# A macaron layer with two expert stages: the first stage scatters with an add at the destination, and ScalarE weighs the down product

## The chip, the cores and the metric

The kernel runs on one core of a Trainium2 chip. The metric is the time of one execution on the device in microseconds (us), the median of three runs. A profile is of one execution by the hardware profiler; its times are read in us from the first instruction of the program.

The engines are TensorE (PE, with its weight loads as PEld), VectorE (DVE), ScalarE (ACT), GpSimd (POOL) and SyncE (SP), which issues most of the DMAs. GpSimd issues the indirect DMAs.

## The reference

The input x has 2 x 2048 tokens of 1024 values in f32. A token names 4 of 32 experts, with 4 weights that sum to one. Three residual steps follow each other:

```python
x = x + 0.5 * ffn(layernorm(x))
x = x + attn(layernorm(x))
x = x + 0.5 * ffn(layernorm(x))     # the same weights, experts and token weights

def ffn(h):                         # rows sorted by expert, one product for each expert
    g = h[tok_sorted] @ gate[e].T   # 1024 -> 512
    u = h[tok_sorted] @ up[e].T     # 1024 -> 512
    o = (silu(g) * u) @ down[e].T   # 512 -> 1024
    o = o * weight_sorted
    return zeros.at[tok_sorted].add(o)
```

The attention part is no part of the change.

## The kernel before

**Stages.** `build` (line 168) runs `moe("m1", ...)`, two attention passes and `moe("m2", ...)`. The first expert stage begins with `routing`: it sorts the (token, expert) pairs into tiles of 128 slots of one expert each, merges a token's repeated experts, writes the normalized rows to DRAM (`normalized_rows`), and copies x to `after_first_moe`, the target that the stage adds to. A slot that no pair fills has weight 0 and, in column 1 of `slot_rows`, a row index beyond the target, so that the scatter leaves it out. An expert has some 4 tiles, rarely 5; the tiles of an expert stand together.

**One tile.** 128 rows of x are gathered by GpSimd (four indirect DMAs of 1 KB a row), turned by VectorE, and split into a high part (ScalarE, `m_x_hi`) and a low part (VectorE, `m_x_lo`). Every product runs in three passes (high x high, high x low, low x high; lines 77 to 79). TensorE computes gate (`ps_g`) and up (`ps_u`), ScalarE the silu and VectorE the product `m_mid`; TensorE transposes the middle (line 830), ScalarE and VectorE split it (`m_m_hi`, `m_m_lo`), and TensorE computes down (`ps_o`, 128 x 1024, two banks of PSUM).

**TensorE's order** (`tile`, line 813) is a pipeline over tiles: up of tile t, down of tile t-1, the transposes of tile t, gate of tile t+1. Down waits for `added` of tile t-2, since `ps_o` exists once.

**Adding to the target.** GpSimd loads the 128 target rows of the tile (`load_sums`, line 743) to `sums`; VectorE computes `sums = ps_o * weight + sums` (`accumulate`, line 960); GpSimd stores the rows (`scatter`, line 750) and waits until they have landed, since the next tile's load may read the same rows. `sums` exists once, and so load, accumulate and scatter of one tile come after those of the tile before. GpSimd's order for a tile t (`step`, line 759) is: the gathers of tile t+3, the scatter of tile t-1 with its landing, the load of tile t.

**Weights.** An expert's three matrices (2 MB each) are loaded by SP in natural order (`load_nat`), turned by VectorE in 4 pieces (`turn`, line 907) and split into high parts (ScalarE, `hi`, line 857) and low parts (VectorE, `lo`, line 930). Gate and down share the natural buffer and the turned buffer (`nat_gd`, `turned_gd`). In the first stage the turned down matrix is also stored to DRAM (line 701), for the second stage; until that store has landed (`down_moved`, line 918) the next gate matrix cannot be turned.

**The order on VectorE** is written out by hand (`tile`, line 966), with four tables that say which tiles are an expert's first (HERE), second (AFTER) and last (LATE), or the only one (ALONE). For a tile n: the low part of x of tile n+1; in an expert's second tile the next gate matrix is turned; in its last tile the low parts of the next gate matrix; then `m_mid`; in the last tile the low parts of up, in the first tile the turning of the next up; then `accumulate(n - 1)`; in the first tile the low parts of down; then `m_m_lo`; the turning of x of tile n+2; in the last tile the turning of the next down matrix.

**The order on ScalarE** (`tile`, line 870): the high part of x of tile n+1; the silu; in the last tile the high parts of the next gate and up; the wait for the down product of tile n-1; in the first tile the high parts of down; then `m_m_hi`.

Of the kernel before, what the change touches and what calls it, by code (L numbers as in the profile page):

```python
# [19 lines left out]
I32 = mybir.dt.int32  # L20
ALU = mybir.AluOpType
ACT = mybir.ActivationFunctionType
# [17 lines left out]
DN = 2 * IB  # L40
OLD = 99
GONE = 64
NOWHERE = 8192
SWITCH_AT = 32
EPS = 1e-5
Q = 32
# [89 lines left out]
class Program:  # L136
# [31 lines left out]
    def build(self):  # L168
        nc = self.nc
        with self.phase() as ctx:  # L170
            self.held, = self.sems(ctx, "all", "held")
            dram = lambda name, shape: nc.dram_tensor(name, shape, F32).ap()
            self.xn = dram("normalized_rows", (N, D))
            self.x1 = dram("after_first_moe", (N, D))
            self.attn = dram("attention_weights", (NT, P, HEADS * P))
            self.turned_down = dram("turned_down_weights", (E, P, 8 * BANK))
            self.out_rows = self.out.rearrange("b s h -> (b s) h")

            self.ident = self.sb(ctx, "ident", [P, P])
            self.slot_rows = self.sb(ctx, "slot_rows", [P, TILES + 1, 2], I32)  # L180
            self.slot_w = self.sb(ctx, "slot_weight", [P, TILES])
            self.x_rows_at = self.sb(ctx, "x_rows_at", [P, 4, TILES + 1], I32)


            tables = self.sb(ctx, "tile_tables", [2 * SWITCH_AT + 1, 2 * (TILES + 1)], I32)
            self.expert = tables[0:1, 0:TILES]
            self.used_tiles = tables[0:1, TILES:TILES + 1]
            self.tables = [tables[k * SWITCH_AT:k * SWITCH_AT + 1, :] for k in (1, 2)]
            self.moe("m1", self.x1, self.routing)
            self.scores_pass()  # L190
            self.values_pass()
            self.moe("m2", self.out_rows)


    def routing(self, load_ahead):
# [4 lines left out]
        with self.phase() as ctx:  # L200
# [6 lines left out]
            iota_t = sb("iota_t", [P, TILES])  # L207
            iota_ei = sb("iota_ei", [P, E], I32)
            iota_ri = sb("iota_ri", [P, P], I32)
            iota_ti = sb("iota_ti", [P, TILES], I32)  # L210
            tok_i = sb("tok_i", [P, AC], I32)
            tok_w = sb("tok_w", [P, AC, 2])
# [71 lines left out]
            @block.sync  # L284
            def _(sp):
                for h in range(2):
                    sp.dma_start(idx[h][:], idx_rows[h]).then_inc(ld[2 * h], 16)
                    sp.dma_start(wts[h][:], w_rows[h]).then_inc(ld[2 * h + 1], 16)
                for g in range(RING):
                    sp.dma_start(x_rows[g][:], x_groups[g]).then_inc(rows_in[g], 16)  # L290
                load_ahead(sp)
                sp.dma_start(self.x1, x_flat).then_inc(x_copied, 16)
                for g in range(GROUPS):
                    sp.wait_ge(scaled, (g + 1) * GT)
                    sp.dma_start(xn_groups[g], x_rows[g % RING][:]).then_inc(rows_stored[g % RING], 16)
                    if g + RING < GROUPS:
                        sp.wait_ge(rows_stored[g % RING], 16)
                        sp.dma_start(x_rows[g % RING][:], x_groups[g + RING]).then_inc(rows_in[g % RING], 16)
                for b in range(RING):
                    sp.wait_ge(rows_stored[b], GROUPS // RING * 16)  # L300
                sp.wait_ge(x_copied, 16)

            @block.scalar
            def _(act):
# [38 lines left out]
            @block.gpsimd  # L343
            def _(pool):
                nc.gpsimd.iota(iota_ei[:], pattern=[[1, E]], base=0, channel_multiplier=0).then_inc(iotas, 1)
                nc.gpsimd.iota(iota_ri[:], pattern=[[1, P]], base=0, channel_multiplier=0).then_inc(iotas, 1)
                nc.gpsimd.iota(iota_ti[:], pattern=[[1, TILES]], base=0, channel_multiplier=0).then_inc(iotas, 1)
                nc.gpsimd.iota(tok_i[:], pattern=[[1, NT], [0, TOPK]], base=0,
                               channel_multiplier=NT).then_inc(iotas, 1)
                nc.gpsimd.memset(ones[:], 1.0).then_inc(zeroed, 1)  # L350
                nc.gpsimd.memset(self.ident[:], 0.0).then_inc(zeroed, 1)
                nc.gpsimd.memset(before[:], 1.0).then_inc(zeroed, 1)
                nc.gpsimd.memset(keep[:], 1.0).then_inc(zeroed, 1)
                nc.gpsimd.memset(final[:], 1.0).then_inc(zeroed, 1)
                pool.wait_ge(zeroed, 5)
                nc.gpsimd.affine_select(out=final[:], in_=final[:], compare_op=ALU.is_ge, fill=0.0,
                                        base=1 - P, pattern=[[0, TOPK]], channel_multiplier=1).then_inc(consts, 1)
                nc.gpsimd.affine_select(out=self.ident[:], in_=self.ident[:], compare_op=ALU.not_equal, fill=1.0,
                                        base=0, pattern=[[-1, P]], channel_multiplier=1).then_inc(consts, 1)

                nc.gpsimd.affine_select(out=before[:], in_=before[:], compare_op=ALU.is_ge, fill=0.0,
                                        base=-1, pattern=[[1, P]], channel_multiplier=-1).then_inc(consts, 1)
                nc.gpsimd.memset(keep[:, :, 0:1], 0.0).then_inc(consts, 1)
                nc.gpsimd.memset(xtok_w[:, 0:1], float(N)).then_inc(consts, 1)

            @block.vector
            def _(dve):
# [3 lines left out]
                    ins.then_inc(step, 1)  # L371
                    dve.wait_ge(step, iv[0])

                dve.wait_ge(iotas, 4)
                for f, i in ((iota_e, iota_ei), (iota_r, iota_ri), (iota_t, iota_ti)):
                    link(nc.vector.tensor_copy(f[:], i[:]))
                link(nc.vector.tensor_scalar(tok_w[:, :, 0], tok_i[:], 1.0, None, ALU.add))
                for q in ld:
# [159 lines left out]
                        last = nc.vector.tensor_scalar(self.x_rows_at[a * Q:(a + 1) * Q, b, :], quads[b * Q:(b + 1) * Q, :],  # L538
                                                       4.0, float(a), ALU.mult, ALU.add)
                link(last)  # L540
                link(nc.vector.tensor_scalar(empty[:], found, 0.0, float(NOWHERE), ALU.is_equal, ALU.mult))
                link(nc.vector.scalar_tensor_tensor(self.slot_rows[:, 0:TILES, 1], found, -1.0, empty[:], ALU.add,
                                                    ALU.add))
                link(nc.vector.tensor_scalar(self.slot_rows[:, TILES:, :], self.slot_rows[:, 0:1, :], 0, None,
# [31 lines left out]
    def moe(self, name, target, routing=None):  # L576

        nc = self.nc
        with self.phase() as ctx:
# [6 lines left out]
            down_d = self.down.rearrange("e (b s) (a i) -> e a s b i", s=Q, a=4)  # L586
            GATE, UP, DOWN = range(3)
            keeps, kept = routing is not None, routing is None
            nat_gd = sb("nat_gate_down", [P, UNIT])
            nat_u = sb("nat_up", [P, UNIT])  # L590
            nat = (nat_gd, nat_u, nat_gd)
# [138 lines left out]
            def _(pool):  # L730
# [19 lines left out]
                def scatter(n):  # L750
# [3 lines left out]
                        bounds_check=N - 1, oob_is_err=False).then_inc(stored, 16)  # L754
                    self.hold(pool, stored, (n + 1) * 16)

                used = used_count(pool)

                def step(t, ahead=True):

                    def body():
                        if ahead:
                            gather(At(t.n + 3, None, 1 - t.par))
                        scatter(t.n - 1)
                        load_sums(t)

                    when(pool, used > t.n, body, lambda: when(pool, used > t.n - 1, lambda: scatter(t.n - 1)))

                gather(At.const(0), True)
                gather(At.const(1), True)  # L770
                load_sums(At.const(0))
                gather(At.const(2))
                gather(At.const(3))
                step(At.const(1))
                pairs(pool, 2, TILES - 3, step)
                step(At.const(TILES - 2), False)
                step(At.const(TILES - 1), False)
                when(pool, used > TILES - 1, lambda: scatter(TILES - 1))

            @block.tensor  # L780
            def _(pe):
# [74 lines left out]
            def _(act):  # L856
                def hi(kind, e):
                    if kept and kind == DOWN:
                        act.wait_ge(down_moved, e * 16 + 16)
                    for i in range(PAIRS):  # L860
                        if keeps or kind != DOWN:
                            act.wait_ge(turned_done[kind], e * PAIRS + (i + 1))
                        nc.scalar.copy(w_hi[:, block_of(kind, i), :].rearrange("p k w -> p (k w)"),  # L863
                                       turned_pair(kind, i)).then_inc(hi_done[kind], 1)

                def x_parts(t):
                    act.wait_ge(xt_done, t.n + 1)
                    nc.scalar.copy(x_hi[:, t.par * DB:(t.par + 1) * DB, :], xt[:]).then_inc(xhi_done, 1)  # L868

                def tile(t, last=False):  # L870
# [14 lines left out]
                    if first:  # L885
                        hi(DOWN, 0)
                    else:
                        found(act, LATE, t.n, next_parts)
                        act.wait_ge(down_done, t.n)
                        found(act, HERE, t.n, lambda e: hi(DOWN, e))  # L890
                    act.wait_ge(mt_done, t.n + 1)
                    nc.scalar.copy(m_hi[:].rearrange("p k t -> p (k t)"), ps_m[:]).then_inc(mhi_done, 1)  # L892
# [8 lines left out]

                while_used(act, used, 3, TILES - 2, tile)
                when(act, used > TILES - 2, lambda: tile(At.const(TILES - 1), last=True))

            @block.vector
            def _(dve):
# [59 lines left out]
                def tile(n, last=False):  # L966
# [10 lines left out]
                    if first:  # L977
                        turn(DOWN, 0)
                        turn(UP, 1)
                        lo(DOWN, 0)  # L980
                    else:
                        found(dve, LATE, n, lambda e: lo(UP, e))
                        found(dve, HERE, n, lambda e: turn(UP, e + 1))
                        accumulate(n - 1)
                        found(dve, HERE, n, lambda e: lo(DOWN, e))
                    dve.wait_ge(mhi_done, n + 1)
                    nc.vector.tensor_tensor(m_lo[:].rearrange("p k t -> p (k t)"), ps_m[:],  # L987
# [24 lines left out]
                with dve.Fori(1, TILES - 1) as n:  # L1012
                    when(dve, used > n - 1, lambda: tile(n))
                when(dve, used > TILES - 2, lambda: tile(TILES - 1, last=True))
                when(dve, used > TILES - 1, lambda: accumulate(TILES - 1))

    def split_weights(self, name, parts, before=None):

# [686 lines left out]
```

## Time and profile before

| | us |
|---|---|
| median of 3 runs | 7307.21 (7303.32 to 7309.35) |
| the profiled execution | 7309.61 |
| its span, first to last instruction | 7307.9 |

| engine | busy us | share of the span | instructions |
|---|---|---|---|
| PE | 6804.5 | 93% | 32880 |
| PEld | 5419.1 | 74% | 32881 |
| DVE | 4245.4 | 58% | 5789 |
| ACT | 2310.5 | 32% | 3591 |
| POOL | 1856.2 | 25% | 2164 |

The mean granted clock of TensorE is 0.971 of its full speed. The routing lasts to some 194 us, the first expert stage to about 2740, the second runs from about 4950 to the end. A row of a time line has the start, the duration, the engine, the line, the instruction with its tiles (out<-in), the number of merged instructions, and in brackets the idle time of the engine before it with what ended it. `m_` stands ahead of the names of both expert stages. In the first, `m_sums` is loaded from `after_first_moe`, in the second from `out_dram`.

### The profile page before, as it was taken

What the parts mean: (1) busy time and instruction counts of PE and PEld (TensorE: products, weight loads), DVE (VectorE), ACT (ScalarE), POOL (GpSimd) and SP (SyncE); (2) the same over time, 40 slices, a digit from 0 to 9 for tenths busy, and PEclk for the clock granted to TensorE, in tenths of its full rate; (3) what the DMA queues carried; (4) which work ended last, traced back from release to release, by engine and by line L of the source; (5) the groups of instructions that cost most, each with busy time, mean ns of one, the idle gap of its engine ahead of it and who ended that gap; (6) DMA issues with size and microseconds to landing.
All of it is one profiled execution on the core that took longest, in us unless ns stands there. A gap on an engine that the chain in (4) does not pass through costs nothing. (4 is left out here: it accounts for less than half of the span.)

```text
span 7307.9 us, 118786 instructions
## 1 busy us (share of the span) xinstructions
PE 6804.5 (93%) x32880; PEld 5419.1 (74%) x32881; DVE 4245.4 (58%) x5789; ACT 2310.5 (32%) x3591; POOL 1856.2 (25%) x2164
## 2 busy tenths in 40 slices
PE   4799999999999996999997999997999999999998
PEld 2677777777777775888886777775888888888886
DVE  8665565556556555666664333435656565656554
ACT  6222222222222223555554222222322222322222
POOL 0333333333333330000000000003343433343433
PEclk9899999999999998999998999998999999999999
DMA  8877777777878852111112222227666666666664
GB/s 294 188 185 187 189 187 190 185 176 184 198 181 195 191 156 78 46 49 46 46 43 94 110 104 103 103 95 183 179 169 182 172 178 168 170 180 181 178 179 128
DMA packets 608793, 1105.31 MB, mean 151 GB/s; under 512 B 45538, under 2 KB 447458, under 8 KB 596192
## 3 DMA queue, kind: packets, MB, share of 16 engines
q1 hardware_dynamic: 462432, 663.04, 36.9%
q0 software_dynamic: 127872, 408.00, 18.5%
q10 hardware_dynamic: 18432, 33.56, 1.2%
q8 instruction: 29, 0.48, 0.0%
q14 instruction: 28, 0.23, 0.0%
HBM read 825.51 MB, written 306.18 MB: 155 GB/s over the span
## 5 line engine op out<-in xcount | busy, mean ns | idle before, releaser
L739 POOL DMA_INDIRECT m_xg<-normalized_rows,m_x_at x1080 | 1136.7, 1053 | 474.5 <-issue 246.2
L77 PE MATMUL m_ps_g<-m_w_hi,m_x_hi 128*128 128x512 f32 x2112 | 881.9, 418 | 94.4 <-DVE m_x_lo L957 80.6
L78 PE MATMUL m_ps_g<-m_w_lo,m_x_hi 128*128 128x512 f32 x2112 | 856.5, 406 | 0.0
L77 PE MATMUL m_ps_o<-m_w_hi,m_m_hi 128*128 128x512 f32 x2112 | 839.9, 398 | 16.9 <-DVE m_m_lo L987 11.5
L79 PE MATMUL m_ps_g<-m_w_hi,m_x_lo 128*128 128x512 f32 x2112 | 853.1, 404 | 0.0
L963 DVE SCALAR_TENSOR_TENSOR m_sums<-m_ps_o,slot_weight,m_sums 128x1024 f32<-128x1024 f32 x264 | 336.2, 1274 | 883.6 <-DMA m_sums<-after_first_moe,m_sums_at 495.9
L79 PE MATMUL m_ps_o<-m_w_hi,m_m_lo 128*128 128x512 f32 x2112 | 839.3, 397 | 0.0
L78 PE MATMUL m_ps_o<-m_w_lo,m_m_hi 128*128 128x512 f32 x2112 | 838.6, 397 | 0.0
L79 PE MATMUL m_ps_u<-m_w_hi,m_x_lo 128*128 128x512 f32 x2112 | 837.5, 397 | 0.0
L77 PE MATMUL m_ps_u<-m_w_hi,m_x_hi 128*128 128x512 f32 x2112 | 837.0, 396 | 0.0
L78 PE MATMUL m_ps_u<-m_w_lo,m_x_hi 128*128 128x512 f32 x2112 | 836.8, 396 | 0.0
L863 ACT CAST m_w_hi<-m_turned_gate_down 128x1024 fp32r<-128x1024 f32 x512 | 499.6, 1047 | 762.7 <-PE m_ps_o L79 671.4
L735 POOL COPY m_x_at<-x_rows_at 128x4 int32 (+1 forms) x270 | 85.7, 317 | 2430.9 <-POOLq L161 2182.6
L868 ACT CAST m_x_hi<-m_xt 128x1024 fp32r<-128x1024 f32 x268 | 281.5, 1050 | 1197.6 <-DVE m_xt L946 1197.6
L892 ACT CAST m_m_hi<-m_ps_m 128x512 fp32r<-128x512 f32 x266 | 155.4, 584 | 1542.2 <-PE m_ps_m L830 1542.2
L934 DVE TENSOR_TENSOR m_w_lo<-m_turned_gate_down,m_w_hi 128x1024 fp32r<-128x1024 f32 x512 | 592.3, 1220 | 81.1 <-ACT m_w_hi L863 81.1
L77 PEld LDWEIGHTS m_ps_g<-m_w_hi,m_x_hi 128*128 128x128 f32 x2112 | 411.7, 195 | 201.3 <-DVE m_x_lo L957 81.6
L928 DVE STREAM_TRANSPOSE m_turned_gate_down<-m_nat_gate_down 128x1024 f32<-128x1024 f32 x392 | 451.7, 1210 | 183.7 <-DMA turned_down_weights<-m_turned_gate_down 162.7
L957 DVE TENSOR_TENSOR m_x_lo<-m_xt,m_x_hi 128x1024 f32 (+1 forms) x268 | 327.2, 1221 | 356.0 <-ACT m_x_hi L868 353.7
L79 PEld LDWEIGHTS m_ps_g<-m_w_hi,m_x_lo 128*128 128x128 f32 x2112 | 409.4, 194 | 100.7
L77 PEld LDWEIGHTS m_ps_o<-m_w_hi,m_m_hi 128*128 128x128 f32 x2112 | 398.6, 189 | 115.0 <-DVE m_w_lo L934 12.3
L78 PEld LDWEIGHTS m_ps_g<-m_w_lo,m_x_hi 128*128 128x128 f32 x2112 | 411.2, 195 | 87.4
(264 smaller groups left out, 12163.8 us busy)
## 6 DMA issues: line engine op xcount, KB each, us to landing
m_nat_gate_down<-n_L_ffn_gate_weight_dram SPq DMA_DIRECT2D x264, 512.0 KB, 11.6
m_nat_up<-in_L_ffn_up_weight_dram SPq DMA_DIRECT2D x264, 512.0 KB, 14.5
m_nat_gate_down<-n_L_ffn_down_weight_dram SPq DMA_DIRECT2D x128, 512.0 KB, 13.9
turned_down_weights<-m_turned_gate_down SPq DMA_DIRECT2D x32, 2048.0 KB, 20.3
m_turned_gate_down<-turned_down_weights SPq DMA_DIRECT2D x32, 2048.0 KB, 8.6
attention_weights<-s_prob_t ACTq DMA_DIRECT2D x128, 256.0 KB, 2.4
v_prob_t<-attention_weights SPq DMA_DIRECT2D x32, 1024.0 KB, 5.8
m_xg<-normalized_rows,m_x_at POOLq DMA_INDIRECT x1080
```

The costliest lines, as they stand in the source:

```text
L77: nc.tensor.matmul(out, x_hi, w_hi, start=start, stop=False)
L78: nc.tensor.matmul(out, x_hi, w_lo, start=False, stop=False)
L79: return nc.tensor.matmul(out, x_lo, w_hi, start=False, stop=stop)
L735: nc.gpsimd.tensor_copy(x_at[t.par][:], self.x_rows_at[:, :, bass.ds(t.n, 1)].rearrange("p b o -> p (b o)")).then_inc(x_at_set, 1)
L739: nc.gpsimd.indirect_dma_start(xg[:, t.par, b * 256:(b + 1) * 256], None, self.xn.rearrange("n (a h) -> (n a) h", a=4), bass.IndirectOffse ...
L863: nc.scalar.copy(w_hi[:, block_of(kind, i), :].rearrange("p k w -> p (k w)"), turned_pair(kind, i)).then_inc(hi_done[kind], 1)
L868: nc.scalar.copy(x_hi[:, t.par * DB:(t.par + 1) * DB, :], xt[:]).then_inc(xhi_done, 1)
L892: nc.scalar.copy(m_hi[:].rearrange("p k t -> p (k t)"), ps_m[:]).then_inc(mhi_done, 1)
L928: nc.vector.transpose(dst, src).then_inc(turned_done[kind], 1)
L934: nc.vector.tensor_tensor(w_lo[:, block_of(kind, i), :].rearrange("p k w -> p (k w)"), turned_pair(kind, i), hi.bitcast(F32), ALU.subtract ...
L957: nc.vector.tensor_tensor(x_lo[:, at, :], xt[:], x_hi[:, at, :].bitcast(F32), ALU.subtract).then_inc(xlo_done, 1)
L963: nc.vector.scalar_tensor_tensor(sums[:], ps_o[:], self.slot_w[:, bass.ds(n, 1)], sums[:], ALU.mult, ALU.add).then_inc(added, 1)
```

## The change

The target of the first expert stage gets 128 spare rows behind its 4096, filled with the first 128 rows of x by one more DMA of the routing on SP's queue. An unused slot of partition p points to row 4096 + p. In the first stage GpSimd no longer loads the target's rows; `sums` holds only the weighted down product, which ScalarE writes (`weigh`), and the scatter adds it to the rows in DRAM (`add_rows`). `weigh(n)` waits for the landing of scatter n-1 (`sums` exists once), and `add_rows(n)` too, before it overwrites the indices. The second expert stage keeps load, accumulate and scatter.

```diff
-            self.x1 = dram("after_first_moe", (N, D))
+            self.x1_slots = dram("after_first_moe", (N + P, D))
+            self.x1 = self.x1_slots[0:N, :]
...
+                sp.dma_start(self.x1_slots[N:, :], x_flat[0:P, :]).then_inc(x_copied, 16)
...
+                nc.gpsimd.iota(spare_i[:], pattern=[[0, 1]], base=N + 1, channel_multiplier=1).then_inc(iotas, 1)
...
-                link(nc.vector.tensor_scalar(empty[:], found, 0.0, float(NOWHERE), ALU.is_equal, ALU.mult))
+                link(nc.vector.tensor_scalar(empty[:], found, 0.0, spare[:], ALU.is_equal, ALU.mult))
...
+            adds = routing is not None
...
+                def add_rows(n):
+
+                    if not (isinstance(n, int) and n == 0):
+                        pool.wait_ge(stored, n * 16)
+                    nc.gpsimd.tensor_copy(sums_at[:], self.slot_rows[:, bass.ds(n, 1), :].rearrange("p o k -> p (o k)")
+                                          ).then_inc(sums_at_set, 1)
+                    pool.wait_ge(sums_at_set, n + 1)
+                    self.hold(pool, added, n + 1)
+                    nc.gpsimd.indirect_dma_start(
+                        target, bass.IndirectOffsetOnAxis(ap=sums_at[:, 1:2], axis=0), sums[:], None,
+                        compute_op=ALU.add).then_inc(stored, 16)
...
                         if ahead:
                             gather(At(t.n + 3, None, 1 - t.par))
-                        scatter(t.n - 1)
-                        load_sums(t)
+                        if adds:
+                            add_rows(t.n - 1)
+                        else:
+                            scatter(t.n - 1)
+                            load_sums(t)
...
+                def weigh(n):
+                    if not (isinstance(n, int) and n == 0):
+                        act.wait_ge(stored, n * 16)
+                    nc.scalar.activation(sums[:], ps_o[:], ACT.Copy, scale=self.slot_w[:, bass.ds(n, 1)]).then_inc(added, 1)
...
                         act.wait_ge(down_done, t.n)
+                        if adds:
+                            weigh(t.n - 1)
                         found(act, HERE, t.n, lambda e: hi(DOWN, e))
...
                         found(dve, HERE, n, lambda e: turn(UP, e + 1))
-                        accumulate(n - 1)
+                        if not adds:
+                            accumulate(n - 1)
                         found(dve, HERE, n, lambda e: lo(DOWN, e))
```

## Rows read from the trace of the kernel before

**Rows 1.** Windows: width, busy time and instructions by engine, then clock, DMA share, GB/s.

```profile
6000.00:7000.00 1000.00, 1000.00 (x4395) 805.97 (x4394) 600.85 (x570) 288.72 (x342) 391.65 (x461) 1.00 0.66 177
...
1033.00:1043.00 10.00, 9.91 (x39) 7.77 (x38) 3.03 (x3) 1.84 (x3) 2.91 (x3) 0.87 1.13 235
1200.00:1210.00 10.00, 9.94 (x42) 8.02 (x43) 3.03 (x3) 1.57 (x3) 2.58 (x3) 1.00 1.13 232
```

**Rows 2.** Line 830, 200 to 2760 us: duration in ns, first and last start.

```profile
L830 PE MATMUL m_ps_m<-ident,m_mid x532: 270/273/477, 225.8 to 2735.8; 128*128 128x128 f32 x178
```

**Rows 3.** Waits of TensorE, 260 to 2740 us: total us, times, longest.

```profile
PE m_ps_m L830 <- DVE m_mid L976: 130.6, 38, 5.3
```

**Rows 4.** Time line of TensorE, four stretches: start, duration, instruction, idle before.

```profile
328.73 0.86 PE L830 MATMUL m_ps_m<-ident,m_mid 128*128 128x128 f32 x4 [1.87 <-DVE m_mid L976]
329.92 0.79 PE L77 MATMUL m_ps_g<-m_w_hi,m_x_hi 128*128 128x512 f32 x1 [0.33 <-issue]
...
1032.14 1.10 PE L830 MATMUL m_ps_m<-ident,m_mid 128*128 128x128 f32 x4 [4.30 <-DVE m_mid L976]
...
1128.49 0.60 PE L830 MATMUL m_ps_m<-ident,m_mid 128*128 128x128 f32 x4
1128.84 0.48 PE L77 MATMUL m_ps_g<-m_w_hi,m_x_hi 128*128 128x512 f32 x1
...
1198.86 0.66 PE L830 MATMUL m_ps_m<-ident,m_mid 128*128 128x128 f32 x4 [1.01 <-DVE m_mid L976]
...
1609.43 0.65 PE L830 MATMUL m_ps_m<-ident,m_mid 128*128 128x128 f32 x4 [1.34 <-DVE m_mid L976]
```

**Rows 5.** Line 701, 200 to 2800 us: its issues and their time to landing.

```profile
L701 SPq DMA_DIRECT2D turned_down_weights<-m_turned_gate_down x31: 678/2532/3270, 232.6 to 2586.0; - x31
...
DMA to landing us min/median/max: 16.7/20.3/21.3
```

**Rows 6.** Waits of VectorE, 400 to 2600 us.

```profile
DVE m_sums L963 <- DMA m_sums<-after_first_moe,m_sums_at: 453.5, 56, 10.2
...
DVE m_turned_gate_down L928 <- DMA turned_down_weights<-m_turned_gate_down: 143.5, 28, 6.3
```

**Rows 7.** Time line of VectorE in a usual handover.

```profile
1026.89 4.62 DVE L928 STREAM_TRANSPOSE m_turned_gate_down<-m_nat_gate_down 128x1024 f32<-128x1024 f32 x4 [5.32 <-DMA turned_down_weights<-m_turned_gate_down]
...
1055.55 1.28 DVE L963 SCALAR_TENSOR_TENSOR m_sums<-m_ps_o,slot_weight,m_sums 128x1024 f32<-128x1024 f32 x1 [8.90 <-DMA m_sums<-after_first_moe,m_sums_at]
...
1067.08 0.68 DVE L976 TENSOR_TENSOR m_mid<-m_mid,m_ps_u 128x512 f32<-128x512 f32 x1
...
1075.17 4.58 DVE L928 STREAM_TRANSPOSE m_turned_gate_down<-m_nat_gate_down 128x1024 f32<-128x1024 f32 x4
```

**Rows 8.** Time line of VectorE in a handover behind five tiles.

```profile
1163.84 1.28 DVE L963 SCALAR_TENSOR_TENSOR m_sums<-m_ps_o,slot_weight,m_sums 128x1024 f32<-128x1024 f32 x1
...
1166.79 4.58 DVE L928 STREAM_TRANSPOSE m_turned_gate_down<-m_nat_gate_down 128x1024 f32<-128x1024 f32 x4
```

**Rows 9.** Groups by line, 400 to 2600 us: busy, mean ns, idle before.

```profile
L868 ACT CAST m_x_hi<-m_xt 128x1024 fp32r<-128x1024 f32 x116 | 121.9, 1051 | 650.5 <-DVE m_xt L946 650.5
```

**Rows 10.** DMA queues: packets, MB, share; issues with us to landing. Two quiet stretches.

```profile
q0 software_dynamic: 144, 0.52, 26.1%
...
after_first_moe<-m_sums,m_sums_at POOLq DMA_INDIRECT x1, 3.4
...
q0 software_dynamic: 212, 0.74, 43.0%
...
m_sums<-after_first_moe,m_sums_at POOLq DMA_INDIRECT x1, 4.2
```

**Rows 11.** Time line of GpSimd in a handover behind five tiles.

```profile
1173.34 0.97 POOL L739 DMA_INDIRECT m_xg<-normalized_rows,m_x_at  x1 [0.81 <-POOL m_x_at L735]
```

**Rows 12.** Windows: the full stretch of a handover behind five tiles.

```profile
1171.00:1194.00 23.00, 23.00 (x102) 18.52 (x101) 15.87 (x16) 5.92 (x7) 6.42 (x7) 1.00 1.01 248
```

**Rows 13.** Line 292: the copy of x.

```profile
DMA to landing us min/median/max: 63.1/63.1/63.1
```

More of the change, by code:

```diff
@@ L42 @@
 GONE = 64
-NOWHERE = 8192
 SWITCH_AT = 32
@@ L188, in build @@
             self.tables = [tables[k * SWITCH_AT:k * SWITCH_AT + 1, :] for k in (1, 2)]
-            self.moe("m1", self.x1, self.routing)
+            self.moe("m1", self.x1_slots, self.routing)
             self.scores_pass()
@@ L209, in routing @@
             iota_ri = sb("iota_ri", [P, P], I32)
+            spare_i = sb("spare_i", [P, 1], I32)
+            spare = sb("spare", [P, 1])
             iota_ti = sb("iota_ti", [P, TILES], I32)
@@ L300, in _ @@
                     sp.wait_ge(rows_stored[b], GROUPS // RING * 16)
-                sp.wait_ge(x_copied, 16)
+                sp.wait_ge(x_copied, 32)
             @block.scalar
@@ L372, in link @@
                     dve.wait_ge(step, iv[0])
-                dve.wait_ge(iotas, 4)
-                for f, i in ((iota_e, iota_ei), (iota_r, iota_ri), (iota_t, iota_ti)):
+                dve.wait_ge(iotas, 5)
+                for f, i in ((iota_e, iota_ei), (iota_r, iota_ri), (iota_t, iota_ti), (spare, spare_i)):
                     link(nc.vector.tensor_copy(f[:], i[:]))
@@ L763, in body @@
                             gather(At(t.n + 3, None, 1 - t.par))
-                        scatter(t.n - 1)
-                        load_sums(t)
-                    when(pool, used > t.n, body, lambda: when(pool, used > t.n - 1, lambda: scatter(t.n - 1)))
+                        if adds:
[3 more added lines that the diff above has]
+                            load_sums(t)
+                    finish = add_rows if adds else scatter
+                    when(pool, used > t.n, body, lambda: when(pool, used > t.n - 1, lambda: finish(t.n - 1)))
                 gather(At.const(0), True)
                 gather(At.const(1), True)
-                load_sums(At.const(0))
+                if not adds:
+                    load_sums(At.const(0))
                 gather(At.const(2))
@@ L777, in _ @@
                 step(At.const(TILES - 1), False)
-                when(pool, used > TILES - 1, lambda: scatter(TILES - 1))
+                when(pool, used > TILES - 1, lambda: (add_rows if adds else scatter)(TILES - 1))
+                if adds:
+                    self.hold(pool, stored, used * 16)
             @block.tensor
@@ L889, in tile @@
                         act.wait_ge(down_done, t.n)
+                        if adds:
+                            weigh(t.n - 1)
                         found(act, HERE, t.n, lambda e: hi(DOWN, e))
@@ L903, in _, with finish @@
                 when(act, used > TILES - 2, lambda: tile(At.const(TILES - 1), last=True))
+                if adds:
+                    def finish():
+                        act.wait_ge(down_done, TILES)
+                        weigh(TILES - 1)
+                    when(act, used > TILES - 1, finish)
             @block.vector
@@ L983, in tile @@
                         found(dve, HERE, n, lambda e: turn(UP, e + 1))
-                        accumulate(n - 1)
+                        if not adds:
+                            accumulate(n - 1)
                         found(dve, HERE, n, lambda e: lo(DOWN, e))
@@ L1014, in _ @@
                 when(dve, used > TILES - 2, lambda: tile(TILES - 1, last=True))
-                when(dve, used > TILES - 1, lambda: accumulate(TILES - 1))
+                if not adds:
+                    when(dve, used > TILES - 1, lambda: accumulate(TILES - 1))
     def split_weights(self, name, parts, before=None):
```

## The prediction, made blind

> **What bounds the kernel now.** I read the page first, then stretches of the two expert stages side by side, then the waits, the time line of TensorE and VectorE over single experts, and last the DMA queues. TensorE is the busiest engine by far. In the second expert stage nothing stops it: 4395 matmuls in 1000 us at a clock of 1.00 [rows 1], and a tile has 76 of them, so a tile takes 1000 x 76 / 4395 = 17.3 us. The first stage does the same arithmetic and is slower. Its transposes of the middle (4 a turn, 532 in all: 132 tiles and one last turn) run from 225.8 to 2735.8 us [rows 2]: 132 periods in 2510.0 us. At 17.3 us, with the last about 8 us short because only a down product is left, they would need 2275. So 235 us are lost there, by my estimate some 10 of them in the first two tiles, which the change leaves as they are. The other 225 are what it can win at most.
>
> They go with one wait: TensorE's transposes wait for VectorE's `m_mid`, 38 times, 130.6 us [rows 3]. The rest comes behind each wait. The gate product starts 1.19 us after the transposes (328.73 to 329.92) instead of 0.35 (1128.49 to 1128.84), 0.84 later [rows 4]. And after a wait of 4.30 us [rows 4] the granted clock is 0.87 over ten us, a part of them at the lower of its two levels (1.2 of 2.4 GHz), where behind a wait of 1.01 us it stays at 1.00 [rows 1, 4]; 13% of 10 us is 1.3 us. The stage keeps 31 turned down matrices [rows 5], one handover of experts each: 225 / 31 = 7.3 us lost per handover.
>
> Why `m_mid` is late: VectorE works in a fixed order, and before it multiplies the middle of an expert's second tile it turns the next gate matrix into a buffer from which 2 MB are still being stored. It idles for that in all 28 handovers of the stretch from 400 to 2600 us, 143.5 us [rows 6], 5.32 in a usual one [rows 7]. Two things make the store late. One is VectorE itself: in the tile ahead it waits for the sums' rows, 453.5 us in all and 8.90 before 1055.55 [rows 6, 7], so that the last tile's `m_mid` starts only at 1067.08 and the down matrix is turned from 1075.17 [rows 7]. The other is the transfer: 20.3 us from issue to landing in the median [rows 5].
>
> The trace has the same handover without the first cause. Once at the start, and behind an expert of five tiles, VectorE has caught up, and TensorE then waits between 1.87 us (the first of five such handovers) and 1.34 (the last), 1.2 in the mean of the five [rows 4]. They are my measure of what the change leaves.
>
> **The change part by part.** *VectorE.* It loses 132 accumulates of 1.28 us [rows 8] and, what counts, the wait for the sums' rows in front of them. Every handover becomes like the five: a wait of 1.2 us. It is no less by this alone. In such a handover the accumulate (1163.84) still stood ahead of the turning of down (1166.79) [rows 8], but the weighing that replaces it stands ahead of `m_hi` on ScalarE, and VectorE needs `m_hi` for `m_lo` before it turns x and down. I take 1.2 us gone here and 1.2 back there.
>
> *ScalarE.* 132 weighings of 128x1024. The trace has no such copy out of PSUM with a scale; the nearest row is the cast of 128x1024 at 1.05 us [rows 9], which I take, with half and twice as ends. Behind one stand, in ScalarE's order, the down matrix's high parts in an expert's first tile, `m_hi`, and the next x. TensorE needs these only after a gate and an up product, two thirds of a tile, so 1.05 us costs nothing there; were that cover gone it would be 132 x 1.05 = 139 us, at most 277. The weighing also waits for the landing of the scatter before it, issued nearly a tile (some 16 us) earlier; in quiet a scatter lands in 3.4 us [rows 10], and that wait then never shows.
>
> *GpSimd and its queue.* A tile loses one indirect load. The scatter becomes an add, always of 128 rows (unused slots go to spare rows). The order changes: GpSimd no longer sits out a scatter's landing and then issues a load ahead of the four gathers; they follow the turning of x. In an on-time handover the first gather went at 1173.34 [rows 11], into the store's time; it can now go soon after 1166.79, when x is turned. The next tile's gathers, which used to come after the store, move into its end.
>
> *The DMA engines.* In the 23 us from the loading of gate to the end of the store they are full (share 1.01 [rows 12]), so engine time put in there makes the store, and with it the wait, later by as much. In quiet a scatter takes 26.1% of 5 us = 1.3 us of all engines; the load, 0.52 of 0.74 MB in 43.0% of 6 us, takes 1.8 [rows 10]. The load went mostly ahead of the full stretch, so its going is worth little there. The add must read the row as the load did and write it as the scatter did. No row shows an add. Lower end: no more than the scatter, +0 (less is excluded, since it moves all that the scatter moved). Upper end: reading and writing do not overlap and hold the engines for a quiet load and a quiet scatter from issue to landing, 4.2 + 3.4 = 7.6 us [rows 10], +6.3. I take the load's engine time, +1.8, the nearest row. The gathers cost 1.8 by the same bytes: I reckon that 1.5 leaves the stretch and 0.9 of the next enters.
>
> The Trainium skill ("DMA: Bandwidth & Descriptors", section "SDMA does more than copy") says that the add unit reduces two streams; if two streams took twice the scatter's time the addition would be 1.3 us, an estimate, and the sum 7208. Its section "Issuing engines are not separate DMA queues" holds that transfers of all issuers share the same 16 engines, which speaks against winning anything by moving an addition to a DMA; the share of 1.01 agrees.
>
> *Sum.* Wait per handover 1.2 + 1.8 - 1.5 + 0.9 = 2.4 us; 2.4 + 0.84 + 1.3 for the clock = 4.5; 31 x 4.5 = 140. Won: 225 - 140 = 85.
>
> *The rest.* The copy of x takes 63.1 us for 16.8 MB [rows 13]; the spare rows add a thirty-second, 2.0 us, on SP's queue ahead of the normalized rows. VectorE's index work hides it; uncovered it costs 2.0. One more iota and one small copy: 0.3 by estimate. At the stage's end an add lands after the last weighing instead of a scatter after the last accumulate: 0 to 4, I take 1.
>
> The profiled execution took 7309.6 us, span 7307.9 and 1.7 around it, 2.4 above the median of 7307.2. Less 84: 7226 against it, 7223 against the median; I say 7224.
>
> **The rivals.**
> *A. The add is cheap and the waits nearly go* (0.20). At +0 the wait is 0.6, the loss 0.6 + 0.84 = 1.4 without a fall of the clock, 31 x 1.4 = 43: 7126. With nothing lost at all it would be 7083. For it: plain packets overlap well (0.52 MB in 1.3 us); against: the full stretch.
> *B. The store comes as late as now* (0.08). If the add costs some 4.4 us more, the wait is again 5 and nothing is won: 7307. For it: already in the five handovers the store, not VectorE's lateness, sets the end.
> *C. Slower: the add holds the engines in the full stretch* (0.21). It decides from +4.4 on, where 1.2 - 0.6 + 4.4 = 5.0 and 5.0 + 0.84 + 1.4 = 7.2. At +6.3 the wait is 6.9, the loss 6.9 + 0.84 + 2.0 = 9.7, 31 x 9.7 = 301: 7384. For it: no row shows how reads and writes of an add overlap; against: what A has for it. The Trainium skill, on the same page under "Latency and other measured facts", gives HBM accesses of up to 2 us at high load; if each of an engine's 8 packets waited for its read alone, an add would take 16 us by that estimate, and no run here shows one.
> *D. The chain does not move* (0.03): the last tile's `m_mid` is late for another reason than the sums, 7307.
>
> **How the numbers follow.** The forecast, 7150 to 7290, has 0.48. A measurement of this kernel tells changes over 0.2%, 15 us. Faster: forecast and A, 0.68. Same: B and D, 0.11. Slower: C, 0.21. The range for eight in ten goes from 7110 (most of A) to 7340 (C up to +5.2). The likeliest case's own is 7150 to 7290.
>
> **What would show it.** Right: `m_sums` is gone from VectorE's waits of the first stage; VectorE's wait for the store stays but shrinks to some 3 us a handover; TensorE's waits for `m_mid` sum to about 75 us, not 131; the four gathers go before the store's time. The store's landing tells the add's price: 20 us cheap, from 23 on dear. Wrong: ScalarE waiting long for a scatter ahead of the weighing, new waits of TensorE for `m_lo`, or `m_mid` of the last tile as late as before.

## The result and the profile after

The changed kernel takes 7097.29 us (median of 4 runs, 7094.75 to 7099.58) against 7306.3 us before (7303.32 to 7309.35). The ratio is 0.9714, with a 95% interval from 0.9697 to 0.9731: 209 us less, where 83 were forecast. The time lies below the forecast's range.

The page of the changed kernel, its line of the engines and the group of the weighing (busy us and mean ns, then the idle time in front):

```profile
PE 6739.6 (95%) x32880; PEld 5387.3 (76%) x32881; DVE 4098.9 (58%) x5658; ACT 2461.4 (35%) x3723; POOL 1765.4 (25%) x2033
...
L893 ACT ACTIVATE m_sums<-m_ps_o,slot_weight 128x1024 f32<-128x1024 f32 x132 | 147.5, 1118 | 1024.5 <-PE m_ps_o L78 1024.5
```

A weighing takes 1.12 us, near the cast that stood for it in the forecast [rows 9]. The 1024.5 us in front of it end with the down product; none of them ends with a scatter's landing.

What TensorE waited for in the first expert stage, from 260 to 2540 us of the changed kernel (us in total, times, longest), which answers to [rows 3]:

```profile
PE m_ps_o L76 <- DVE m_m_lo L1026: 2.7, 1, 2.7
PE m_ps_g L76 <- issue: 1.8, 4, 0.5
PE m_ps_m L854 <- DVE m_mid L1014: 1.5, 2, 1.1
```

The 38 waits for `m_mid` have become 2, and 130.6 us have become 1.5. The middle of the stage, in windows of the kernel before and of the changed one, in this order (width, then busy time and instructions of PE, PEld, DVE, ACT and POOL, then the granted clock, the DMA share and GB/s):

```profile
400.00:2400.00 2000.00, 1878.67 (x7976) 1495.12 (x7975) 1196.40 (x1130) 510.01 (x615) 739.86 (x841) 0.97 0.79 187
```

```profile
400.00:2400.00 2000.00, 1996.76 (x8744) 1605.03 (x8744) 1184.96 (x1124) 691.25 (x794) 730.93 (x805) 1.00 0.85 176
```

In the same 2000 us TensorE does 8744 matmuls instead of 7976, at a clock of 1.00 instead of 0.97. 8744 matmuls at 76 a tile are 115 tiles, 17.4 us each, against 17.3 in the second stage [rows 1]. The stage has almost nothing left to win in its middle.

Two waits in front of VectorE's work led there. The first answers to [rows 6], from 400 to 2500 us:

```profile
DVE m_turned_gate_down L966 <- DMA turned_down_weights<-m_turned_gate_down: 3.6, 3, 1.9
```

VectorE waited for the store of the turned down matrix in all 28 handovers of the stretch before, and in 3 now. Two things moved. VectorE comes on time, in every handover as in the five that the forecast took as its measure; and the store, issued 31 times, lands 2.7 us sooner after its issue, 17.6 instead of 20.3 us [rows 5]:

```profile
L706 SPq DMA_DIRECT2D turned_down_weights<-m_turned_gate_down x31: 391/797/2343, 235.1 to 2391.7; - x31
...
DMA to landing us min/median/max: 16.6/17.6/19.9
```

One handover of the changed kernel on VectorE (start, duration, instruction, idle time before):

```profile
1008.01 0.69 DVE L1026 TENSOR_TENSOR m_m_lo<-m_ps_m,m_m_hi 128x512 fp32r<-128x512 f32 x1 [1.05 <-ACT m_m_hi L923]
...
1009.78 4.58 DVE L966 STREAM_TRANSPOSE m_turned_gate_down<-m_nat_gate_down 128x1024 f32<-128x1024 f32 x4
...
1034.71 4.62 DVE L966 STREAM_TRANSPOSE m_turned_gate_down<-m_nat_gate_down 128x1024 f32<-128x1024 f32 x4
```

The first line shows the 1.2 us that were "gone here and back there": VectorE waits 1.05 us for `m_hi`, behind the weighing. The last line has no bracket: the next gate matrix is turned without a wait for the store, which would have idled 5.32 us there [rows 7]. VectorE, not the store, is now the last to arrive.

### The profile page after: what moved, and what is told of

The parts are those of the page before. It is cut to its first block and busy times, and to the rows that moved or that the text cites. A ratio compares the mean times of both kernels' runs of the same rounds, so it can differ in the third digit from the quotient of the medians.

```text
span 7093.0 us, 117999 instructions
## 1 busy us (share of the span) xinstructions
PE 6739.6 (95%) x32880; PEld 5387.3 (76%) x32881; DVE 4098.9 (58%) x5658; ACT 2461.4 (35%) x3723; POOL 1765.4 (25%) x2033
## 5 line engine op out<-in xcount | busy, mean ns | idle before, releaser
L76 PE MATMUL m_ps_g<-m_w_hi,m_x_hi 128*128 128x512 f32 x2112 | 861.7, 408 | 82.6 <-DVE m_x_lo L995 79.9
L77 PE MATMUL m_ps_g<-m_w_lo,m_x_hi 128*128 128x512 f32 x2112 | 839.6, 398 | 0.0
L78 PE MATMUL m_ps_g<-m_w_hi,m_x_lo 128*128 128x512 f32 x2112 | 838.5, 397 | 0.0
L740 POOL COPY m_x_at<-x_rows_at 128x4 int32 (+1 forms) x270 | 59.5, 220 | 2603.7 <-POOLq L160 2365.8
L1014 DVE TENSOR_TENSOR m_mid<-m_mid,m_ps_u 128x512 f32<-128x512 f32 x266 | 180.1, 677 | 592.2 <-PE m_ps_u L78 588.9
L893 ACT ACTIVATE m_sums<-m_ps_o,slot_weight 128x1024 f32<-128x1024 f32 x132 | 147.5, 1118 | 1024.5 <-PE m_ps_o L78 1024.5
L78 PEld LDWEIGHTS m_ps_o<-m_w_hi,m_m_lo 128*128 128x128 f32 x2112 | 399.2, 189 | 98.3
L77 PEld LDWEIGHTS m_ps_o<-m_w_lo,m_m_hi 128*128 128x128 f32 x2112 | 399.5, 189 | 97.8
## 6 DMA issues: line engine op xcount, KB each, us to landing
turned_down_weights<-m_turned_gate_down SPq DMA_DIRECT2D x32, 2048.0 KB, 17.6
```

Source lines behind the costliest of these rows:

```text
L76: nc.tensor.matmul(out, x_hi, w_hi, start=start, stop=False)
L77: nc.tensor.matmul(out, x_hi, w_lo, start=False, stop=False)
L78: return nc.tensor.matmul(out, x_lo, w_hi, start=False, stop=stop)
L740: nc.gpsimd.tensor_copy(x_at[t.par][:], self.x_rows_at[:, :, bass.ds(t.n, 1)].rearrange("p b o -> p (b o)")).then_inc(x_at_set, 1)
L893: nc.scalar.activation(sums[:], ps_o[:], ACT.Copy, scale=self.slot_w[:, bass.ds(n, 1)]).then_inc(added, 1)
L1014: nc.vector.tensor_tensor(by_block(mid), by_block(mid), by_column(ps_u), ALU.mult).then_inc(mid_done, 1)
```

## The experiments

All are changes of the one or the other kernel, timed beside the kernel before. They are told in the order in which they take the forecast's sum apart.

### VectorE's wait for the sums' rows, taken away alone

The kernel before; in the first stage the load stays on its place of GpSimd's queue, but it fetches 7/8 of a row from the normalized rows into a tile that nobody reads, and VectorE multiplies by the weight without waiting for it.

```diff
-                        sums[:], None, target, bass.IndirectOffsetOnAxis(ap=sums_at[:, 0:1], axis=0)).then_inc(sums_in, 16)
+                        scrap[:], None, unread if alone_product else target, bass.IndirectOffsetOnAxis(ap=sums_at[:, 0:1], axis=0)).then_inc(sums_in, 16)
...
                 def accumulate(n):
+                    if alone_product:
+                        if not (isinstance(n, int) and n == 0):
+                            dve.wait_ge(stored, n * 16)
+                        dve.wait_ge(down_done, n + 1)
+                        nc.vector.tensor_scalar(sums[:], ps_o[:], self.slot_w[:, bass.ds(n, 1)], None, ALU.mult).then_inc(added, 1)
+                        return
```

> The kernel before, with one thing taken away: VectorE no longer waits for the sums' rows. The load stays where it was on GpSimd's queue (7/8 of a row, from the normalized rows, into a tile that nobody reads), VectorE only multiplies by the weight, the plain scatter stays; the addition is left out. Theory: the lateness of VectorE goes and the store's transfer stays as it was (landing about 20 us), so that every handover looks like the five on-time ones: TensorE waits 1.2 us each, 31 x (7.3 - 2.0) = 160 us won, 7145. Rival 1, all of the gain is VectorE's wait: 7097 to 7105 here, too, and no waits of TensorE. Rival 2, the gain is in the DMAs alone: about 7300.

Measured: 7175.23 us, ratio 0.9822 (0.9805 to 0.9838), 131.5 us less than before. TensorE's waits, and VectorE's from 400 to 2400 us:

```profile
PE m_ps_m L838 <- DVE m_mid L990: 42.1, 28, 2.2
...
DVE m_turned_gate_down L936 <- DMA turned_down_weights<-m_turned_gate_down: 62.0, 26, 3.2
...
DMA to landing us min/median/max: 16.5/20.1/20.8
```

The store lands as before (20.1 us, the third line), VectorE still waits for it, and TensorE waits 42.1 us over 31 handovers, 1.4 each, where the five on-time handovers had 1.2. So the five were the right measure for this part, and rival 1, by which the wait was the whole story, falls. The time is 30 us over the 7145 that was expected. (7175.2 - 7097.3) / 31 is 2.5 us lost a handover beside the changed kernel; the working behind 7145 had 2.0 and took the whole 225 us of the forecast as winnable, where the changed kernel wins 209.

### The load, taken away as well

VectorE's edit is that of the run above.

```diff
                     self.hold(pool, sums_at_set, t.n + 1)
+                    if alone_product:
+                        return
                     nc.gpsimd.indirect_dma_start(
                         sums[:], None, target, bass.IndirectOffsetOnAxis(ap=sums_at[:, 0:1], axis=0)).then_inc(sums_in, 16)
```

> As e1_unwaited, and the load is gone altogether; plain scatter, GpSimd still sits out its landing ahead of the gathers; the addition is left out. Theory: the load's 1.8 us of engine time stood inside the full stretch and not ahead of it, as the prediction had it: the store lands in 18.3 to 18.6 us instead of 20.3, TensorE's waits go to near 0, 7095 to 7105. Rival, the prediction's reading (the load goes ahead of the stretch): the landing stays within 0.4 us of that of e1_unwaited, and the time within 15 us of it.

Measured: 7096.38 us, ratio 0.9715 (0.9699 to 0.9732), 79 us less than with the load. TensorE's waits for the middle, and the store:

```profile
PE m_ps_m L833 <- DVE m_mid L985: 0.2, 1, 0.2
...
DMA to landing us min/median/max: 16.4/18.2/19.1
```

The store lands 1.9 us sooner, about what the load takes of all engines in quiet, that is, beside no other DMA (1.8 us for whole rows, [rows 10]; 1.6 for 7/8 of them, by estimate). The rival, which was the forecast's own reading, is wrong: the load stood in the full stretch. The issues say why, here from the run with the unread load, GpSimd's line first and SP's second:

```profile
964.02 1.00 POOL L753 DMA_INDIRECT m_scrap<-normalized_rows,m_sums_at  x1 [0.93 <-POOL m_sums_at L748]
...
964.83 2.22 SPq L601 DMA_DIRECT2D m_nat_gate_down<-n_L_ffn_gate_weight_dram  x4
```

The load is issued 0.8 us before the gate matrix, and it takes some 5 us to land. The gate matrix and the store behind it on SP's queue share the engines with it from the start. With the load goes its place on GpSimd, too: the four gathers behind it start 0.9 to 1.9 us earlier against the gate matrix (handovers at 964.83 and, without the load, at 942.72). The next experiment shifts them further, and that is worth 0.6 us of landing, so most of the 1.9 is the load itself.

This kernel has neither the add, nor ScalarE's weighing, nor the new place of the gathers, and its time is the changed kernel's. The two steps, 131.5 and 79 us, make up the whole gain.

### The order of the gathers, put back

The changed kernel, in which GpSimd again sits out the landing ahead of the gathers.

```diff
                         compute_op=ALU.add).then_inc(stored, 16)
+                    self.hold(pool, stored, n * 16 + 16)
```

> The changed kernel, but GpSimd waits for the add's landing before it goes on to the next gathers, as the kernel before did with its scatter. Theory: the four gathers move some 5 us later, into the store's stretch; the landing goes from 17.6 to about 19.3, the slack of 0.7 us is used up and TensorE waits about 1 us a handover: 7140 to 7155. Rival, the order of the gathers does not matter: 7097 and a landing of 17.6.

Measured: 7098.09 us (7092.16 to 7107.44), ratio 0.9714 (0.9698 to 0.973). TensorE's waits for the middle, and the store:

```profile
PE m_ps_m L855 <- DVE m_mid L1015: 1.1, 2, 0.8
...
DMA to landing us min/median/max: 17.6/18.2/19.5
```

The landing moves by 0.6 us and not by 1.7, and TensorE's waits for `m_mid` stay at 1.1 us in all. The theory misses. The rival holds for the time: with the load gone, 0.6 us of landing stay within the slack, and the gathers' order is worth nothing.

### The weighing, put back on VectorE

```diff
-                        if adds:
-                            weigh(t.n - 1)
...
-                        if not adds:
-                            accumulate(n - 1)
+                        accumulate(n - 1)
```

`accumulate` is there the product with the weight alone, without the wait for a load.

> The changed kernel, but VectorE scales the down product, in the place where it accumulated before; ScalarE does not. Theory: ScalarE's part of the change is worth nothing: VectorE is done with it as early as ScalarE (accumulate end and m_hi end fell together in the on-time handovers), and 0.7 us of slack covers the rest: 7092 to 7105. Rival, the move to ScalarE is a part of the gain: 1.2 us more on VectorE's chain in each handover, 0.5 of it over the slack, with 0.84 behind it: 31 x 1.3 = 41, 7138.

Measured: 7094.63 us (7088.48 to 7101.47), ratio 0.9711 (0.9695 to 0.9727). ScalarE in place of VectorE, one of the two things that the change is called after, is worth nothing that can be measured here, as the theory had it. VectorE's own instruction takes 1.27 us:

```profile
L1001 DVE TENSOR_SCALAR m_sums<-m_ps_o,slot_weight 128x1024 f32<-128x1024 f32 x132 | 168.1, 1273 | 218.7 <-PE m_ps_o L78 217.3 <-issue 1.3
```

### A plain scatter in the add's place

```diff
-                        target, bass.IndirectOffsetOnAxis(ap=sums_at[:, 1:2], axis=0), sums[:], None,
-                        compute_op=ALU.add).then_inc(stored, 16)
+                        target, bass.IndirectOffsetOnAxis(ap=sums_at[:, 1:2], axis=0), sums[:], None).then_inc(stored, 16)
```

> The changed kernel with a plain scatter in the add's place; the addition is left out. Theory: an add takes twice the engine time of a scatter (2.6 against 1.3 us), so the store lands about 1 us earlier (16.6), but no wait is left to win: 7090 to 7097. Rival, the add costs nothing: the landing stays at 17.6.

Measured: 7086.85 us (two runs), ratio 0.9701 (0.9682 to 0.9721), 10 us less than with the add; the two intervals overlap, so the 10 us are not clear of the noise. The store lands in 17.4 us in the median, 0.2 sooner; the theory's 16.6 misses, and the landing is nearly the rival's. The issues of the add in the changed kernel and of the plain scatter in this one (ns: smallest, median, largest), each with its time to landing:

```profile
L770 POOL DMA_INDIRECT after_first_moe<-m_sums,m_sums_at x132: 1576/1620/1638, 250.6 to 2534.0; - x132
...
DMA to landing us min/median/max: 6.0/6.5/12.1
```

```profile
L770 POOL DMA_INDIRECT after_first_moe<-m_sums,m_sums_at x132: 980/990/999, 250.2 to 2527.4; - x132
...
DMA to landing us min/median/max: 3.3/3.4/10.3
```

The time on the engines is seen at the stage's end, where the last add and the last scatter move alone (packets, MB, share of the 16 engines in 8 us from the issue):

```profile
q0 software_dynamic: 144, 0.52, 42.9%
```

```profile
q0 software_dynamic: 144, 0.52, 16.3%
```

By itself an add is two to three times as dear: 1.62 us of GpSimd instead of 0.99, 6.5 us to landing instead of 3.4, and 3.4 us of all engines instead of 1.3, over the 2.6 of the theory. That is 2.1 us more than a scatter, near the forecast's +1.8. On the store it weighs 0.2 us.

### More DMA work behind the add

Two kernels scatter the same rows plainly to unused tensors as well, one and three times. The next tile's weighing and add wait for these landings, too.

```diff
                         compute_op=ALU.add).then_inc(stored, 16)
+                    for rows in self.spill:
+                        nc.gpsimd.indirect_dma_start(
+                            rows, bass.IndirectOffsetOnAxis(ap=sums_at[:, 1:2], axis=0), sums[:], None).then_inc(stored, 16)
```

> The changed kernel with one more DMA per tile: behind the add the same rows are also scattered plainly to an unused tensor. Theory (engine time in the full stretch makes the store later by as much): up to 1.3 us more, of which 0.7 are slack: waits of up to 0.6 us, 7097 to 7140. Rival, the stretch is not limited by engine time: 7097.

> As e6_one_more with three more plain scatters per tile, 3.9 us of engine time. Theory: the store lands 2.5 to 3.9 us later (20.1 to 21.5), TensorE waits 1.8 to 3.2 us a handover, the clock falls behind the longer ones: 31 x (1.8 to 3.2 + 0.84 + 1.3) = 120 to 165, 7217 to 7262. Rival, no limit by engine time: under 7110.

Measured: 7155.74 us with one (ratio 0.9793, 0.9774 to 0.9813) and 7237.57 with three (0.9905, 0.9886 to 0.9925). TensorE's waits for the middle, and the store, with one:

```profile
PE m_ps_m L858 <- DVE m_mid L1018: 30.8, 30, 2.3
...
DMA to landing us min/median/max: 16.3/18.9/20.0
```

and with three:

```profile
PE m_ps_m L858 <- DVE m_mid L1018: 80.4, 32, 4.1
...
DMA to landing us min/median/max: 16.2/20.2/21.0
...
DVE m_turned_gate_down L970 <- DMA turned_down_weights<-m_turned_gate_down: 85.1, 26, 4.8
```

With one the store lands 1.3 us later, as much as a scatter takes of the engines in quiet, and the time is 16 us over the upper end of what was expected, since the waits are 1.0 us a handover and not 0.6. Three give the waits and the time that were expected, 2.6 us and 7238, and 2.6 us of landing, which is less than three times 1.3. Nothing but indirect DMAs was added, and the wait of TensorE for VectorE's middle comes back. It comes through the store: with three, VectorE waits for the store in 26 handovers from 400 to 2400 us (the last line). ScalarE's weighing waits for the added scatters as well there (346.3 us, 34 times), but that wait falls behind VectorE's late `m_mid` (it ends at 1009.48 where `m_mid` starts at 1008.19), and TensorE has no new wait but the one for `m_mid`. A part of the price may be the gathers. The added issues on GpSimd push them into the stretch: in single handovers, the last gather is issued 0.3 us behind the gate matrix in the changed kernel, 2.0 with one scatter, and with three all four come behind it. That is DMA work in the stretch as well, and the runs do not part the two. So in this stage engine time in the stretch of the store is what TensorE pays for.

### A second add beside a second scatter

To price an add in the full stretch, one more indirect DMA per tile goes to 128 rows of its own, once as an add, once plainly.

```diff
                         compute_op=ALU.add).then_inc(stored, 16)
+                    nc.gpsimd.indirect_dma_start(
+                        self.extra, bass.IndirectOffsetOnAxis(ap=self.extra_at[:, 0:1], axis=0), sums[:], None,
+                        compute_op=ALU.add).then_inc(stored, 16)
```

> The changed kernel with one more indirect DMA per tile right behind the add: a second add of the same rows, onto 128 rows that nothing else uses. It measures what an add costs in the full stretch, beside e9_more_plain, which has a plain scatter in the same place. Theory: a packet of an add takes twice the engine time of a scatter's, so the store lands 1 to 1.3 us later than in e9 and TensorE waits that much longer: 30 to 45 us above e9, 7185 to 7205. Rival (an add starts so late after its issue that much of it runs behind the store): within 12 us of e9.

> As e8_more_add with a plain scatter in the second add's place. Both theories: as e6_one_more, landing 18.9, TensorE waits about 1 us a handover, 7150 to 7162.

Measured: 7163.57 us with the add (ratio 0.9795, 0.9778 to 0.9811), 7123.53 plainly (0.9744, 0.9727 to 0.976). With the add:

```profile
PE m_ps_m L861 <- DVE m_mid L1021: 36.6, 29, 2.5
...
DMA to landing us min/median/max: 15.4/19.6/21.2
```

and plainly:

```profile
PE m_ps_m L860 <- DVE m_mid L1020: 9.3, 20, 1.2
...
DMA to landing us min/median/max: 16.0/18.2/19.9
```

The difference of 40 us, 1.4 us of landing and 0.9 us of wait a handover is about what was expected of an add that costs twice a scatter (1 to 1.3 us and 30 to 45 us). Both are lower than expected, by over 20 us: a scatter to 128 rows that follow each other costs 26 us here, a scatter to the tokens' rows cost 58 in the run above. Which of the two, the neighbourhood of the rows or that they are always the same, makes it cheaper was not tried.

## Why the prediction was wrong

*Where the time was lost* held. The waits for `m_mid`, the 0.84 us behind each and the fall of the clock were what there was to win; of the 225 us, the stage gave 206: it runs from 228.3 to 2531.9 us, 2303.6, instead of 2510.0 [rows 2]. The missing 19 are spread. The first two tiles take 28.8 and 20.0 us instead of 17.3 each, 14 over where 10 were set aside; the others take 17.38 in the mean, some 10 us in all; and the last, which is only a down product, takes 11.8 instead of 9.1 before. The wait in the second tile alone is

```profile
257.07 1.11 PE L854 MATMUL m_ps_m<-ident,m_mid 128*128 128x128 f32 x4 [8.68 <-DVE m_mid L1014]
```

and the stage loses it still (7.04 us before). That its first store hides behind fewer tiles than the others is a reading of the start of the stage, and no run tried it.

*VectorE's wait and the five handovers* held: taken away alone, 131.5 us, and 1.4 us of wait left where 1.2 were forecast.

*The load* is the step that failed: "The load went mostly ahead of the full stretch, so its going is worth little there." It was counted at nothing and is worth 1.9 us of landing and 79 us of time. The rows for it were at hand: in the kernel before, too, it is issued 0.9 us ahead of the gate matrix. In the handover behind five tiles that the forecast took as its measure:

```profile
1170.65 1.00 POOL L747 DMA_INDIRECT m_sums<-after_first_moe,m_sums_at  x1 [0.81 <-POOL m_sums_at L744]
...
1171.56 2.56 SPq L601 DMA_DIRECT2D m_nat_gate_down<-n_L_ffn_gate_weight_dram  x4
```

The full stretch of [rows 12] begins at 1171.00, with the load under way.

*The add* was mis-sized in the same sum: +1.8 us a handover, taken from the load, where 0.2 us of landing were measured and at most some 10 us of time. The price of an add was not misjudged, but its effect was: by itself it takes 2.1 us more of the engines than a scatter, and a second add costs 1.4 us of landing more than a second scatter as soon as the waits are there. That the time hardly moves fits the slack: VectorE arrives later than the store. That the landing hardly moves fits the issue times. In the handover of the time line above, one add is issued at 1008.35, 6.2 us ahead of the gate matrix (1014.55), and lands 6.3 us later, just when the stretch begins. The next is issued at 1025.66 and lands only after 10.4 us. From 1026.0 to 1030.4 its queue, q0, moves nothing, while 92 of the store's 128 packets go (16 KB each, those that are not under 8 KB); its data follows from 1030.4 to 1035.4 (the third line):

```profile
DMA packets 282, 1.69 MB, mean 383 GB/s; under 512 B 16, under 2 KB 190, under 8 KB 190
...
q1 hardware_dynamic: 282, 1.69, 108.2%
```

```profile
q0 software_dynamic: 142, 0.52, 52.5%
```

The second add of the run above is issued at 963.12, 4.3 us ahead of a gate matrix (967.39), and lands 7.0 us later, within the stretch. That these times are why so little of the first add reaches the store was only argued; no run shifted the add by itself.

*The gathers*, -1.5 and +0.9, make -0.6 together. Their old order, put back, moves the landing by 0.6 us. The net was right in size, which may be luck: the two parts were guesses, and no run measured them one by one. In time they are worth nothing, since no wait was left.

With 0 for the load and +1.2 for add and gathers the sum held a wait of 2.4 us a handover. With -1.9 for the load and +0.2 for the add it is 1.2 - 1.9 + 0.2 - 0.6 = -1.1, that is no wait at all, which is what happened. Either term put right alone would have left a wait, 0.5 us with the load and 0.8 with the add, and by the forecast's own prices a time of some 7125 or 7134. Both lie below the 7150 at which its range starts, and both terms are needed for 7097. Rival A had that outcome (7083 with nothing lost, 7126 at an add for +0), and its price of the add nearly held on the store, though the add is not cheap by itself; but A, too, has nothing for the load.

*ScalarE's weighing* costs nothing, as forecast; in the changed kernel the wait for the scatter in it never shows. That the 1.2 us saved on VectorE come back through `m_hi` is seen in the time line and in the run with the weighing on VectorE.

*The spare rows' copy* was held to be hidden. The first gate product of the stage starts at 213.86 us instead of 211.07. In the two other kernels without the copy it starts at 211.25 and 209.91, in the others with it between 212.10 and 214.02. So some 2 to 3 us are paid there for the copy, the iota and the small copy together; which of them was not tried.

The Trainium skill says that the add unit reduces two streams ("DMA: Bandwidth & Descriptors", section "SDMA does more than copy"). The trace agrees that an add is dearer than a plain scatter: 3.4 us of all engines against 1.3, more than the twice that the estimate took. The estimate's sum, 7208, missed as mine did: it laid the add's price on the store and left the load out.

## What to carry to other kernels

A transfer that is issued just ahead of a critical one is not out of its way: compare the issue times and add its engine time to the stretch, also when it is taken out. Where a stall is a race between two late arrivals, price both, and then the slack behind the winner; a cost under the slack is worth nothing and the same cost above it is paid in every round. Of a change with several parts, ask which part the end depends on: here the removed load did nearly all the work, once as a wait and once as traffic, and the move to another engine none.

## What the runs showed of the hardware that was not expected

An indirect scatter with an add, 128 rows of 4 KB, keeps GpSimd for 1.62 us and lands after 6.5 us, in the median of 132; a plain one takes 0.99 and 3.4. Of all 16 DMA engines the add takes 3.4 us where it moves alone, the plain one 1.3. And a plain scatter of the same size to 128 rows that follow each other and are always the same cost the kernel 26 us, one to the tokens' rows 58 us (a difference between two kernels; which property does it is open).
